# Attention's first loads and first row maxima moved into the last pass of the stage before it, with buffers laid over that stage's blocks and its state products regrouped

## The diff under test

- `q_stack`, `k_stack`, `v_sb` and the small tiles of the maxima are allocated outside both stages. The first stage's blocks `u_sb`, `z_sb`, `dt_sb`, `ub_sb` and `xc_pad` become views of them.
- In the last pass of the first stage, SyncE loads the stacks and v of sequence 0 once the blocks below them are free; GpSimd fills the spare rows of the stacks; TensorE and VectorE make the 38 items of the first group between the pieces of values, q and k, in PSUM banks 0 to 2, with q and k in banks 5 to 7; and the maxima's row is written. The second stage starts with the 11 items of the second group.
- In every pass, six instead of five input projections precede the output projection, ScalarE reads the first two of the next sequence at the end of the pass before, an exponential of one column stands ahead of the copy of the state products, and the products of the state (`state_out`) stand closer together, with the values' first pair split in two halves between them.

```diff
@@ -139,6 +139,12 @@
 W_BANK = 6
 O_BANK = 7
+EARLY_BANK = (0, 1, 2)
+QK_LAST = (5, 6, 7, 5, 6, 7, 5, 6)
+EARLY_FIRST, EARLY_EACH = 3, (3, 4, 4, 4, 4, 4, 4, 4, 4)
...
+        q_stack = sb("q_stack", [P, NH, T], BF16)
+        k_stack = sb("k_stack", [P, NH, T], BF16)
+        v_sb = sb("v_sb", [P, 2, NT, NH, HS + 1])
+        m_part = sb("m_part", [P, NHALF, GH, NT])
+        m_all = sb("m_all", [P, GH * NT])
+        m_split = sb("m_split", [P, 4, GH * NT], BF16)
+        m_rows = sb("m_rows", [2 * GH * NT, P], BF16)
+        spare_rows = ctx.enter_context(nc.semaphore("spare_rows"))
+        maxima_made = ctx.enter_context(nc.semaphore("maxima_made"))
...
+        def as_blocks(stack, heads):
+            return stack[:, heads, :].bitcast(F32).rearrange("p (c h) t -> p c (h t)", h=2)
+        def load_group(sp, s, g):
+            for qk, dst in enumerate((q_stack, k_stack)):
+                n = g // 2 * 2 + qk
+                for slot in range(SLOTS):
...
+                    rows = parts_dram[s, n, which, g % 2 * GH * HS:(g % 2 + 1) * GH * HS, :]
+                    sp.dma_start(dst[slot * HS:(slot + 1) * HS, g * GH:(g + 1) * GH, :],
+                                 rows.rearrange("(h d) t -> d h t", d=HS)).then_inc(sem[f"stack_in{g}"], 16)
+        def max_products(pe, s, k, bank):
+            g, i = divmod(k, NMI)
+            j, heads, qt, seg, w = MAX_ITEMS[i]
+            if i == 0:
+                pe.wait_ge(sem[f"stack_in{g}"], at(f"stack_in{g}", s, STEPS[f"stack_in{g}"]))
+            pe.wait_ge(sem["max_read"], at("max_read", s, with_minima(two_back(k))))
+            diagonal = seg * BANK + w == (qt + 1) * P
+            for m in range(heads):
+                h = g * GH + j + m
+                out_cols = ps[:, bank, m * w:(m + 1) * w]
+                last = nc.tensor.matmul(out_cols, q_stack[0:STACK, h, qt * P:(qt + 1) * P],
+                                        k_stack[0:STACK, h, seg * BANK:seg * BANK + w],
+                                        start=True, stop=not diagonal)
+                if diagonal:
+                    last = nc.tensor.matmul(out_cols[:, w - P:w], ident_h[:], mask_qk[:], start=False, stop=True)
+            last.then_inc(sem["max_scores"], 1)
...
+        def max_reduce(dve, s, k, bank):
...
+            src = ps[:, bank, 0:heads * w].rearrange("p (h k) -> p h k", h=heads)
+            nc.vector.tensor_reduce(m_part[:, seg, j:j + heads, qt], src, axis=AX.X, op=ALU.max, negate=True
+                                    ).then_inc(sem["max_read"], 1)
+        def max_split(dve, s, g):
...
+        def max_turned(pe, s, g, bank):
...
+        def max_copied(dve, s, g, bank):
...
+        def write_rows(sp, s, g):
+            sp.wait_ge(sem["max_copied"], at("max_copied", s, g + 1))
+            for m in range(2):
+                sp.dma_start(q_stack[STACK + m:STACK + m + 1, g * GH:(g + 1) * GH, :],
+                             m_rows[m * GH * NT:(m + 1) * GH * NT, :]).then_inc(sem["max_rows"], 16)
@@ -310,11 +396,10 @@
             stats2 = fsb("stats2", [P, NT, 6])
             small1 = fsb("small1", [P, 5, 2 * NT])
             small2 = fsb("small2", [P, 5, NT])
-            xc_pad = fsb("xc_pad", [P, NC, TAPS - 1 + T])
-            u_sb = fsb("u_sb", [P, NC, T])
-            z_sb = fsb("z_sb", [P, NC, T])
-            dt_sb = fsb("dt_sb", [P, NC, T])
-            ub_sb = fsb("ub_sb", [P, NC, T])
+            xc_pad = v_sb[:].rearrange("p a t h e -> p (a t h e)")[:, 0:NC * (TAPS - 1 + T)].rearrange(
+                "p (c t) -> p c t", c=NC)
+            u_sb, z_sb = as_blocks(q_stack, slice(0, NH // 2)), as_blocks(q_stack, slice(NH // 2, NH))
+            dt_sb, ub_sb = as_blocks(k_stack, slice(0, NH // 2)), as_blocks(k_stack, slice(NH // 2, NH))
             state_sb = fsb("state_sb", [P, BANK])
             part = fsb("part", [P, 3, 4, T], BF16)
             rest = fsb("rest", [P, 2, T])
@@ -497,9 +582,19 @@
                         sp.dma_start(v_dram[s], v_aug[:].rearrange("p t h e -> p (t h e)")).then_inc(sem["v_stored"], 16)
                     def body(s, late=True, back=True, front=True, ahead=True):
+                        if not front:
+                            sp.wait_ge(sem["gated"], at("gated", s - 1, NC))
+                            for g in range(2):
+                                load_group(sp, 0, g)
+                            sp.dma_start(v_sb[:, 0].rearrange("p t h e -> p (t h e)"), v_dram[0]
+                                         ).then_inc(sem["v_loaded"], 16)
                         if late:
                             for n in range(1, 4):
                                 parts(s - 2, n)
+                        if not front:
+                            sp.wait_ge(sem["branch0"], at("branch0", s - 1, NU))
+                            for g in range(2, NG):
+                                load_group(sp, 0, g)
                         if back:
...
                     body(n_seq - 1, ahead=False)
                     body(n_seq, front=False, ahead=False)
                     for n in range(1, 4):
+                        if n == 3:
+                            sp.wait_ge(spare_rows, 4)
+                            write_rows(sp, 0, 0)
                         parts(n_seq - 1, n)
...
                                     src[:, 2 * u + a, k * P:(k + 1) * P], ident[:])
                         return last
-                    def tile_pair(u, lhs, weight, chunks, bias=None):
-                        for a in range(2):
+                    def tile_pair(u, lhs, weight, chunks, tiles=(0, 1), bias=None):
+                        for a in tiles:
...
                             pe.wait_ge(sem["feature_major1"], at("feature_major1", s, u + 3))
                         turn(u, xn).then_inc(sem["turned2"], 1)
-                    def qk(s, u, front):
+                    def qk(s, u, front, last=False):
                         n, half = divmod(u, 2)
-                        pe.wait_ge(sem["feature_major2"], at("feature_major2", s, (2, 4, 3, 4, 2, 4, 2, 4)[u]))
-                        if u in QK_LATE:
+                        bank = QK_LAST[u] if last else QK_BANK[u]
+                        pe.wait_ge(sem["feature_major2"], at("feature_major2", s, (3 if last else 2, 4, 3, 4, 2, 4, 2, 4)[u]))
+                        if last:
+                            pe.wait_ge(sem["qk_rest"], at("qk_rest", s, max(u - 2, 0)))
+                        elif u in QK_LATE:
                             pe.wait_ge(sem["qk_rest"], at("qk_rest", s, u - 2))
                         else:
...
                             pe.wait_ge(sem["feature_major1"], at("feature_major1", s - 2, u + 3))
                         turn(u, x_ahead).then_inc(sem["turned0"], 1)
-                    def values(s, u):
-                        pe.wait_ge(sem["feature_major2"], at("feature_major2", s, u + 1))
-                        if u >= 2:
-                            pe.wait_ge(sem["v_ready"], at("v_ready", s, u - 1))
-                        else:
-                            pe.wait_ge(sem["residual1"], at("residual1", s, u + 3))
-                        tile_pair(u, xt, w_attn_sb[:, :, 2 * D:3 * D], KC).then_inc(sem["v_proj"], 1)
+                    def values(s, u, tiles=(0, 1)):
+                        if 0 in tiles:
+                            pe.wait_ge(sem["feature_major2"], at("feature_major2", s, u + 1))
+                            if u >= 2:
+                                pe.wait_ge(sem["v_ready"], at("v_ready", s, u - 1))
+                            else:
+                                pe.wait_ge(sem["residual1"], at("residual1", s, u + 3))
+                        last = tile_pair(u, xt, w_attn_sb[:, :, 2 * D:3 * D], KC, tiles)
+                        if 1 in tiles:
+                            last.then_inc(sem["v_proj"], 1)
                     def body(s, late=True, back=True, front=True, ahead=True):
...
-                            for u in range(5):
+                            for u in range(6):
                                 in_proj(s, u)
                         for u in range(NU):
                             if late and u < len(QK_LATE):
                                 qk(s - 2, QK_LATE[u], front)
                             if back:
                                 out_proj(s - 1, u)
-                        if front:
-                            for u in range(5, 12):
+                        if not front:
+                            maxima(EARLY_FIRST)
+                        if front:
+                            for u in range(6, 12):
                                 in_proj(s, u)
...
                         if back:
                             turn2(s - 1, 0, ahead)
                             turn2(s - 1, 1, ahead)
-                        for u in range(NU - 1):
-                            if front:
-                                state_out(s, 2 * u + 2)
-                                state_out(s, 2 * u + 3)
```

(177 more changed lines are left out.)

78 lines of the change are left out of this document (29 added, 49 removed).

## What the kernel has to compute

```python
x = x + mamba(_layernorm(x))     # in projection 256 -> 1024, causal conv of 4 taps, silu,
                                 # dt and B projections, scan h = h*(1-dt) + ub, gate, out projection
x = x + ffn(_layernorm(x))       # activations and weights quantised in blocks of 32 to FP6, 256 -> 256
x = x + attention(_layernorm(x)) # 16 heads of 16, causal softmax over 1024 positions, projection
x = x + ffn(_layernorm(x))
# x: (16, 1024, 256) float32
```

```python
dt = softplus(dt_raw @ W_dt + b_dt); Bp = B_raw @ W_Bp
dt = clip(dt, 0.0001, 1.0); ub = u * Bp
h = h * (1.0 - d_t) + ub_t           # per step
y = (ys + D_param * u) * silu(z); return y @ W_out
```

## The kernel as it stood

| | us |
|---|---|
| median of 3 runs | 3718.07 (3715.8 to 3719.61) |
| the profiled execution | 3712.89 |
| its span, first to last instruction | 3710.7 |
| PE busy | 3473.4 (94%) |
| DVE (VectorE) busy | 3202.4 (86%) |
| ACT (ScalarE) busy | 2378.8 (64%) |
| POOL (GpSimd) busy | 517.1 (14%) |
| mean granted clock of TensorE | 0.984 of full |

### Its profile

The page is one execution under the profiler, slowest core; times in us unless marked ns, Lnnn a source line. Parts: engine busy times, 40 slices in busy tenths (PEclk is TensorE's granted clock), DMA queues, the critical chain, the costliest instruction groups (busy, mean ns, idle before and its releaser), DMA issues.

```text
span 3710.7 us, 61783 instructions
## 1 busy us (share of the span) xinstructions
PE 3473.4 (94%) x21447; PEld 1904.5 (51%) x21704; DVE 3202.4 (86%) x5936; ACT 2378.8 (64%) x4226; POOL 517.1 (14%) x652
## 2 busy tenths in 40 slices
PE   6999999999999996799999999999999999999997
PEld 3555555555555554344455455455445545545544
DVE  6899999999999987688988988988988898898895
ACT  5566666666666663276666766766666666676674
POOL 0000000000000000112222212221221222221123
PEclk8999999999999998799999999999999999999999
DMA  2122222222222212644444434443344344443311
GB/s 82 40 81 92 88 88 80 88 80 80 83 80 80 80 69 80 122 70 77 75 75 76 71 68 71 76 85 55 70 87 75 59 76 75 76 76 73 61 30 46
DMA packets 160087, 278.15 MB, mean 75 GB/s; under 512 B 26928, under 2 KB 77360, under 8 KB 151664
## 3 DMA queue, kind: packets, MB, share of 16 engines
q1 hardware_dynamic: 159856, 275.08, 32.6%
HBM read 172.24 MB, written 101.71 MB: 74 GB/s over the span
## 4 chain that ended last, share of the span: by engine, by line
PE 42%; DVE 12%; ACT 3%; issue 2%; POOL 0%; DMA 0%; SPq 0%; another core or an unknown queue 0%; DVEq 0%; POOLq 0%; ACTq 0%
PE ps L1252 12%; PE ps L1213 11%; PE ps L1235 9%; DVE m_part L1557 8%; PE ps L1278 3%; PE ps L1295 3%; PE ps L1217 2%; ACT prob L1436 2%; ACT xn_c L1454 1%; PE ps L1261 1%; PE ps L1286 1%; DVE xn_c L283 1%; DVE xq_c L278 0%; DVE qs_c L269 0%; PE ps L1269 0%
## 5 line engine op out<-in xcount | busy, mean ns | idle before, releaser
L1436 ACT ACTIVATE prob<-ps 128x512 f32<-128x512 f32 (+1 forms) x2432 | 1270.7, 581 | 668.3 <-PE ps L1235 503.1
L1557 DVE TENSOR_REDUCE m_part<-ps 128x1 f32<-128x512 f32 (+3 forms) x2432 | 1445.1, 653 | 236.6 <-PE ps L1217 129.5
L1213 PE MATMUL ps<-k_stack,q_stack 96*128 96x512 bf16 (+3 forms) x3072 | 852.2, 332 | 66.6 <-DVE m_part L1557 34.6
L1235 PE MATMUL ps<-q_stack,k_stack 128*128 128x512 bf16 x2815 | 729.8, 321 | 7.4 <-ACT prob L1436 1.1
L1252 PE MATMUL ps<-prob,v_sb 128*17 128x512 f32 (+3 forms) x6144 | 570.3, 489 | 22.8 <-issue 4.3
L1520 POOL TENSOR_SCALAR_AFFINE_SELECT prob<-prob 128x512 f32<-128x512 f32 x512 | 333.3, 663 | 1624.2 <-ACT prob L1436 1624.2
L533 PE MATMUL ps<-xt,w_in_sb 128*128 128x512 f32 x1024 | 465.3, 602 | 29.7 <-ACT xc_pad L766 24.7
L1213 PEld LDWEIGHTS ps<-k_stack,q_stack 96*128 96x128 bf16 x3072 | 288.8, 98 | 385.0 <-DVE m_part L1557 233.2
L1235 PEld LDWEIGHTS ps<-q_stack,k_stack 128*128 128x128 bf16 x3072 | 268.4, 97 | 251.4 <-ACT prob L1436 77.7
L1217 PE MATMUL ps<-mask_qk,ident_h 128*128 128x128 bf16 x2048 | 396.5, 222 | 0.0
L533 PEld LDWEIGHTS ps<-xt,w_in_sb 128*128 128x128 f32 x1024 | 190.5, 192 | 263.4 <-issue 208.0
(11 more groups left out here) (139 smaller groups left out, 4261.0 us busy)
## 6 DMA issues: line engine op xcount, KB each, us to landing
parts_dram<-part SPq DMA_DIRECT2D x192, 256.0 KB, 2.1
q_stack<-parts_dram SPq DMA_DIRECT2D x384, 128.0 KB, 4.5
k_stack<-parts_dram SPq DMA_DIRECT2D x384, 128.0 KB, 6.9
v_dram<-v_aug SPq DMA_DIRECT2D x16, 1088.0 KB, 4.2
v_sb<-v_dram SPq DMA_DIRECT2D x16, 1088.0 KB, 6.1
x_ahead<-in_L_attn_a_x SPq DMA_DIRECT2D x16, 1024.0 KB, 6.3
x_res<-in_L_attn_a_x SPq DMA_DIRECT2D x16, 1024.0 KB, 7.5
mid_dram<-x_mid SPq DMA_DIRECT2D x16, 1024.0 KB, 5.0
```

Source lines behind the costliest of these rows:

```text
L1213: last = nc.tensor.matmul(out_cols, q_stack[0:STACK, h, qt * P:(qt + 1) * P], k_stack[0:STACK, h, seg * BANK:seg * BANK + w], start=True, ...
L1235: last = nc.tensor.matmul(ps[:, E_BANK[x % 3], m * w:(m + 1) * w], k_stack[:, h, kb * P:(kb + 1) * P], q_stack[:, h, q0:q0 + w], start=Tru ...
L1436: nc.scalar.activation(prob[:, y % PROBS, j * PACK[i]:(j + 1) * PACK[i], 0:w], ps[:, E_BANK[x % 3], 0:PACK[i] * w].rearrange("p (h q) -> p ...
L1557: nc.vector.tensor_reduce(m_part[:, seg, j:j + heads, qt], src, axis=AX.X, op=ALU.max, negate=True).then_inc(sem["max_read"], 1)
```

## Forecast, written ahead of the run

The prediction took TensorE as nearly always busy in the passes, VectorE close behind, and TensorE as idle at the seam. Passes 28 us plus seam 30 us, 58 us saved, gave 3660 us, between 3632 and 3692 us.

## On the chip

Change in run time: -0.89%.

The changed kernel takes 3684.38 us (median of 4, 3682.63 to 3686.39) against 3717.39 us before (4 runs): ratio 0.9911, 95% interval 0.9899 to 0.9923. That is 33 us less, where the forecast had 58 us. Its profiled execution has a span of 3680.9 us; TensorE is busy for 95% of it, VectorE for 87%.

The account below looks back on a forecast made before the run.

Parts of the forecast that it names:

- The seam's term: Seam from first stage to attention: first exponential at about 1529 us instead of 1559.5 us, 30 us saved.
- its 8 us for a longer last pass: Last pass of the first stage: 24 reductions, 14 us, partly fill smaller holes and, with products and row write, lengthen it 8 us.
- VectorE's holes: Last pass of the first stage: a hole of 9.36 us takes fourteen reductions at 0.57 us; the other 24 partly fill smaller ones.
- the estimate of 6 to 7 us: Start of attention: some 11 items of the second group are left after the block's end, 6 to 7 us.
- The passes' term: Overlapped passes of the first stage: 2 us saved in each of 14 full passes, 28 us.
- half of TensorE's waits: Full passes of the first stage: half of TensorE's waits of 3.9 us a pass counted as saved, 2 us each.
- VectorE's wait for the decays: First-stage passes: one wait of 2.95 us is much of VectorE's idle time; tighter state groups and early exponential table shorten its road.
- The strongest way to the other side: First-stage passes: ScalarE's earlier reads and regrouped values delay the decays, 3 us in each of 14, about 3730 us; slower 0.04.

## Review

### Why the prediction was right on the sign, near on the seam, and wrong on the passes

**The main cause of the 33 us is the seam between the two stages.** With the seam's part of the change alone (order of the passes as before) the kernel took 3691.1 us against 3715.5 us: 24.5 us, three quarters of the whole. Half of that is the early loads: the first product of the second stage came 16.9 us after VectorE's last work of the first stage before, and 5.2 us after it now, which is the barrier. The other half is the 38 maxima of the first group: put back behind the barrier, with the loads left early, they made the kernel 11.4 us slower than the full change (3695.8 to 3684.4 us).

**The seam's term, 30 us, was somewhat too large.** The stretch from the last pass's first output projection to the first exponential fell from 126.9 to 104.2 us, by 22.7 us, in the changed kernel and by 24.4 us with the seam alone. What lies behind TensorE's last product of the stage was sized well: it fell from 55.0 to 16.4 us, 38.6 us, where the forecast's 30 us and its 8 us for a longer last pass make 38 us. The term that was mis-sized is the cost of the maxima in the last pass, 8 us. The prediction took VectorE's holes as the room for them. But TensorE ran its last 24.2 us of that stage, from the first transpose of the normalised tiles on, without one hole, and each product of the maxima put there pushes the rest back: 37.8 us in the changed kernel, 13.6 us more, of which TensorE was busy for 34.9 us. With each reduction reading only a quarter of its columns the stretch was still 33.6 us, all of it busy on TensorE. So TensorE's products are 9.4 us of the 13.6 us, and the pace of the reductions the other 4.2 us. The last 2.3 us of the miss lie ahead of that stretch and go with TensorE's granted clock there, not with the items: a kernel without the maxima in the last pass has them too.

The gain of the maxima is then a difference: from TensorE's last product of the stage to the first exponential the kernel with the maxima behind the barrier took 41.5 us and the changed one 16.4 us, 25.1 us less, for 13.3 us more in the last pass. Behind the barrier TensorE's granted clock was 0.55 over these items, in the last pass 0.95. The clock is a rival for a part of the difference, and no run changed it alone; against it speaks that VectorE, in the kernel before, made the 38 reductions there in 21.75 us without a gap. The 11 items of the second group that are left ahead of the first exponential took 7.4 us from the first product to it, near the estimate of 6 to 7 us. That the first exponential came at 1528.1 us, where the forecast had about 1529 us, is luck: 8.7 us of the shift were there before the last pass began, and the forecast had given all of it to the seam.

**The passes' term, 28 us, failed.** The prediction took half of TensorE's waits, 2 us of each full pass, as time. TensorE's waits did fall, from 38.6 to 31.4 us in 920 us, yet a pass went from 88.93 to 88.83 us: 0.1 us. The time still lay in the stated range, 3632 to 3692 us, since the range was wide enough to lose almost all of this term. Three steps of it were wrong:

- It put the cost of ScalarE's new order at nothing in the sum and had it only as the way to the other side. One read moved back in that order was worth 1.2 us a pass. This is the largest part.
- It took half of TensorE's waits as time, but VectorE works through one fixed list as well. It was busy for 822 of the 889 us of ten passes beside TensorE's 851 us, and its real waits were 4.6 us a pass, 3.4 us of them for the state products. With that one read in its old place and the rest of the new order kept, TensorE's waits were 21.5 us in ten passes instead of 38.0 us, and a pass was 1.3 us shorter than before the change: a third of the 3.9 us of waits, not half.
- It read VectorE's wait for the decays, 2.95 us, from one of the last passes. In a normal pass VectorE makes eight statistics of a sequence ahead at that place, and the wait is 0.33 us. The wait to look for was the one for the state products, and this the change did shorten, by 1.57 us a pass.

**What ate the 1.57 us is a wait of the same length that the change made.** It put ScalarE's read of the first q piece behind the second logarithm and decay (2.3 us), while VectorE's list still has the use of that piece right behind the first scan. VectorE's waits for it are 15.7 us in ten passes, as much as was saved on the state products. With the read alone moved ahead of that logarithm, the wait vanished, a pass took 87.63 us, and the kernel 3663.7 us, 21 us less than the changed kernel (19 us, if each is taken against the kernel before as it ran beside it). So the new order is worth time in the passes, 1.3 us in each of 14 or some 18 us, and the reason why it did not show is one instruction's place in ScalarE's order. That the tighter state groups bring it is likely from VectorE's wait for the state products, but they were not run apart from the sixth projection and ScalarE's early reads, so their share is not shown. The Trainium skill says why place alone matters: ScalarE's and VectorE's queues are strict first in, first out, and matmuls start and complete in program order (PSUM — Partial Sum Buffer, "Engine vs sequencer instructions"). By that rule a read that is ready waits for whatever stands ahead of it, and the trace agrees: TensorE had finished the q piece at 1224.5 us, ScalarE began the second logarithm at 1224.9 us and read the piece only at 1227.1 us, and VectorE, done with its first scan at 1226.3 us, stood for 1.57 us.

**The rest, some 8 us.** The seam alone took 3691.1 us and the full change 3684.4 us; the two ratios, 0.9932 and 0.9911, have intervals that overlap (0.9915 to 0.9948 and 0.9899 to 0.9923). In the traces 2.7 us of it lie in the second pass, from pass 0's logarithm table to pass 1's: it fell from 85.8 to 83.1 us, was 83.1 to 83.6 us in every kernel with the new order, and 86.4 us with the old order put back. The ten full passes gave 1 us. The table of pass 0 itself was loaded 6.1 us earlier than before (77.5 to 71.4 us), but at 74.0 and 75.5 us in two other kernels with the same pass order and at 74.9 us with the old order put back, so how much of it is the change's stays open. The exponential of one column placed early moves a table load of 1.28 us out of the road of the state copy; it wasn't timed by itself. The Trainium skill has the same 1283 ns for the load (ScalarE: Activation LUTs, "What ACT_TABLE_LOAD costs"), and the trace agrees.

**The strongest way to the other side** was that ScalarE's earlier reads and the regrouped values would hold up the decays, by 3 us a pass. The decays were not held up: VectorE's wait for them is 0.33 us before and after. But the engine was the right one. ScalarE's new order did hold VectorE up, at the read of the q piece, by 1.57 us a pass, just enough to cancel the gain of the passes and not to turn it.

### What to carry to other kernels

When several engines each run a fixed order, ask for every one of them what its waits are in a normal pass, and take the gaps from a pass that repeats, not from the last ones. A wait that a change removes is only won if nothing else in the same list comes due later than before: after moving work in one engine's order, look for a new wait of equal size on the engine that reads it. And when work is moved into an earlier stage, its room is counted on every engine that it uses; here the reductions had holes and their products had none.

### What the runs showed of the hardware that was not expected

In pass 0, TensorE's granted clock differed between the executions. The 16 products that make the state (16 x 512 columns) took 3.65 us at a granted clock of 1.00 (2.4 GHz) in the three executions where TensorE had idled 1.75, 1.95 and 2.07 us just before. They took 5.35 us at a mean granted clock of 0.68 (1.2 GHz for most of it) in the three where it had idled 2.84, 3.14 and 3.45 us. The second of the rows below is from the kernel before, the first from the changed one:

```profile
58.33 3.65 PE L701 MATMUL ps<-q_stack,w_x_sb 128*64 128x512 f32 x16 [2.07 <-ACT q_stack L900]
```

```profile
59.82 5.35 PE L603 MATMUL ps<-u_sb,w_x_sb 128*64 128x512 f32 x16 [3.45 <-ACT u_sb L771]
```

So the lower clock cost 1.7 us in this group, and it is part of why the first pass of kernels with the same order ended up to 4 us apart: its logarithm table came at 71.4 and 71.7 us where the group ran at the higher clock and at 74.0 and 75.5 us where it did not. Six executions do not show that the pause itself is the cause.
